# Inverse square roots and mask sigmoids by logarithm and exponential on ScalarE instead of powers on GpSimd

**Trace summary.** How to read it: one execution, slowest core, us unless ns; L and a number is a source line. 1 busy time by engine, 2 the same in 40 slices (tenths; PEclk the granted TensorE clock), 3 DMA queues, 4 the chain that set the end, 5 groups by cost and what they waited for, 6 DMA issues and landing times.

```text
span 615.6 us, 18280 instructions
## 1 busy us (share of the span) xinstructions
PE 528.9 (86%) x7930; PEld 394.2 (64%) x7930; DVE 336.9 (55%) x507; ACT 344.2 (56%) x594; POOL 88.9 (14%) x71
## 2 busy tenths in 40 slices
PE   3799999999939999999999999989688898787730
PEld 1379998999727666766766666756556566565530
DVE  5731005100163676767677675467775867676543
ACT  1243334322356888877877877575575667555311
POOL 0000000000000001011001101114151515144143
PEclk9889999999978999999999999899998998779675
DMA  9899984580000000000000000000010110102102
GB/s 347 338 312 411 407 332 167 220 314 12 3 1 3 2 2 4 4 2 2 3 4 3 2 3 2 3 2 2 3 37 2 69 49 23 70 2 105 68 34 102
DMA packets 13418, 53.41 MB, mean 87 GB/s; under 512 B 2200, under 2 KB 2584, under 8 KB 9248
## 3 DMA queue, kind: packets, MB, share of 16 engines
q1 hardware_dynamic: 13200, 52.18, 22.3%
q10 hardware_dynamic: 144, 0.13, 0.1%
HBM read 43.92 MB, written 8.39 MB: 85 GB/s over the span
## 4 chain that ended last, share of the span: by engine, by line
PE 58%; POOL 11%; ACT 9%; DVE 8%; issue 7%; DMA 3%; SPq 1%; POOLq 1%; ACTq 0%; DVEq 0%
PE psum L734 9%; PE psum L745 9%; POOL small L329 9%; PE psum L860 8%; PE psum L837 7%; PE psum L811 7%; PE psum L869 4%; PE psum L674 3%; PE psum L791 3%; DMA cst<-in_consts 3%; ACT g_sb L473 2%; DVE arena L1212 2%; PE psum L897 2%; ACT arena L459 2%; PE psum L816 1%
## 5 line engine op out<-in xcount | busy, mean ns | idle before, releaser
L329 POOL TENSOR_TENSOR small<-small,cst 128x8 f32<-128x8 f32 (+1 forms) x24 | 73.6, 3068 | 512.4 <-ACT small L507 374.4
L860 PEld LDWEIGHTS psum<-s_src,g_sb 128*64 128x64 f32 x2560 | 84.8, 145 | 33.8 <-issue 22.1
L1122 DVE TENSOR_TENSOR st<-arena 128x576 f32<-128x576 f32 x128 | 90.9, 752 | 8.6 <-PE psum L816 8.5
L860 PE MATMUL psum<-s_src,g_sb 128*64 128x64 f32 x2560 | 93.8, 232 | 0.0
L837 PE MATMUL psum<-c2w,out 64*64 64x320 f32 x1024 | 91.0, 473 | 0.0
L473 ACT ACTIVATE g_sb<-psum 128x640 f32<-128x640 f32 x128 | 84.0, 713 | 2.3 <-PE psum L837 2.0
L811 PE MATMUL psum<-cst,st 128*128 128x128 f32 x512 | 72.4, 286 | 7.9 <-DVE st L1122 5.1
L811 PEld LDWEIGHTS psum<-cst,st 128*128 128x128 f32 x512 | 56.9, 144 | 34.2 <-issue 24.6
L465 ACT ACTIVATE s_src<-psum 128x1152 f32<-128x1152 f32 x64 | 72.3, 1129 | 11.0 <-PE psum L816 11.0
L403 ACT ACTIVATE s_src<-psum,b 128x128 f32<-128x128 f32 x128 | 36.6, 368 | 67.7 <-PE psum L734 67.7
L734 PEld LDWEIGHTS psum<-st,arena 128*128 128x128 f32 x512 | 59.5, 192 | 0.9 <-issue 0.2
(11 more groups left out here) (140 smaller groups left out, 591.1 us busy)
## 6 DMA issues: line engine op xcount, KB each, us to landing
arena<-in_w SPq DMA_DIRECT2D x32, 1024.0 KB, 10.0
x<-in_x SPq DMA_DIRECT2D x16, 512.0 KB, 10.1
out_y<-x SPq DMA_DIRECT2D x16, 512.0 KB, 3.1
c2w<-in_c2w SPq DMA_DIRECT2D x1, 640.0 KB, 14.0
cst<-in_consts SPq DMA_DIRECT2D x1, 433.0 KB, 16.5
offw<-in_offw SPq DMA_DIRECT2D x2, 144.0 KB, 14.1
c3w<-in_c3w SPq DMA_DIRECT2D x2, 128.0 KB, 14.4
c1w<-in_c1w ACTq DMA_DIRECT2D x1, 128.0 KB, 3.9
```

Source lines behind the costliest of these rows:

```text
L329: return po.tensor_tensor(r, v, cst[:, C_ROOT:C_ROOT + 1].broadcast_to([P, n]), ALU.pow)
L860: ins = mm(bank[5][h * CB:(h + 1) * CB, c:c + PIX], g_sb[:, n % 2, i, h, j * CB:(j + 1) * CB], s_src[:, n % 2, chunk, i * PIX:(i + 1) * PI ...
L1122: dv.tensor_tensor(st[:, 2 * (n % 2) + h, :].rearrange("p (k a b) -> p k a b", k=TAPS, a=IMG_H), spread(hats[:, w % 4, h, q, 1], 3, full), ...
```

**Old kernel.**

| what | value |
|---|---|
| time, median of 3 | 615.06 us (612.42 to 617.26) |
| profiled execution: time, span | 617.42 us, 615.6 us |
| busy PE, DVE, ACT, POOL | 528.9, 336.9, 344.2, 88.9 us |
| POOL power (L329), 24 times | 73.6 us busy, 3068 ns mean |
| share of the chain of waits: PE, POOL, ACT, DVE | 58%, 11%, 9%, 8% |
| mask sigmoid (L448), 16 times | 4.6 us busy, 289 ns each |
| table loads of ScalarE | 8 of 1283 ns |

**Reference program.**

```python
# layers 0 and 1: mixture of experts on the pooled image
x_norm = (x_pool - mu) / sqrt(var + EPS) * gamma + beta
combine = top-2 softmax gates of x_norm @ wg.T + bg
h = silu(einsum('bd,ehd->beh', x_norm, w1) + b1)
x = x + einsum('bed,be->bd', einsum('beh,edh->bed', h, w2) + b2, combine)
# layers 2 and 3: bottleneck with a deformable 3x3 convolution
o = relu(norm1(conv1x1(x)))                       # 256 -> 64 channels
off_x, off_y, m = split(conv3x3(o) + off_b)       # 9 taps each
mask = sigmoid(m)
o = relu(norm2(deform_conv3x3(o, off_x, off_y, mask, w2)))
x = relu(norm3(conv1x1(o)) + x)                   # 64 -> 256 channels
# layer 2: batch norm with given statistics
# layer 3: group norm, (xg - mean) * rsqrt(var + eps), 32 groups, per image
```

**Modification.** GpSimd's power is gone. The three group-norm roots and the layer-norm and batch-norm roots are exp(-0.5 ln(v)) on ScalarE, each followed by a Newton step, which for the layer and batch norms replaces a square root, a reciprocal and a Newton step. The mask is 1/(1 + e^-m): ScalarE takes the exponential, GpSimd adds one, ScalarE forms exp(-ln(d)), and GpSimd refines that in three operations. The table set is loaded by hand: the one with both functions at the start and after each expert layer, the silu set before each expert loop. TensorE's last waits are moved to the semaphore of the finished root.

```diff
@@ gpsimd
-            def root(v, r, n):
-                return po.tensor_tensor(r, v, cst[:, C_ROOT:C_ROOT + 1].broadcast_to([P, n]), ALU.pow)
-            def root1(t):
-                po.wait_ge(LB.f_ve, t + 1)
-                root(small[:, R_F + 3, 0:8], small[:, R_F + 4, 0:8], 8).then_inc(LB.f_sd, 1)
-            def root2(t):
-                po.wait_ge(LB.g_ve, t + 1)
-                root(small[:, R_G + 3, 0:8], small[:, R_G + 4, 0:8], 8).then_inc(LB.g_sd, 1)
+            def denominators(w):
+                po.wait_ge(e_ready, w + 1)
+                po.tensor_scalar(ed[:, w % 2, 1], ed[:, w % 2, 0], 1e38, 1.0, ALU.min, ALU.add).then_inc(den_ready, 1)
+            def masks(w):
+                po.wait_ge(y_ready, w + 1)
+                m = mask[:, w % 2].rearrange("p a k -> p (a k)")
+                step(po.tensor_tensor(ed[:, w % 2, 0], m, ed[:, w % 2, 1], ALU.mult))
+                step(po.tensor_scalar(ed[:, w % 2, 0], ed[:, w % 2, 0], -1.0, 2.0, ALU.mult, ALU.add))
+                po.tensor_tensor(m, m, ed[:, w % 2, 0], ALU.mult).then_inc(mask_ready, 1)
             def scales3(t):
                 po.wait_ge(LB.z_ve, t + 1)
+                po.wait_ge(LB.z_sd, t + 1)
...
-                step(root(v, r, 32))
+            for w in range(2):
+                denominators(w)
+                masks(w)
             for v in range(len(VISITS) + 1):
-                if tile_of(v - 1, 1) is not None:
-                    root2(tile_of(v - 1, 1))
+                if 2 <= v + 1 < len(VISITS):
+                    masks(v + 1)
+                if v + 2 < len(VISITS):
+                    denominators(v + 2)
                 if tile_of(v - 2, 1) is not None:
                     scales3(tile_of(v - 2, 1))
-                if tile_of(v - 2, 0) is not None:
-                    root1(tile_of(v - 2, 0))
-            po.wait_ge(LB.z_ve, TILES)
-            root(small[:, R_Z + 1, 0:32], small[:, R_Z + 2, 0:32], 32).then_inc(LB.z_sd, 1)
@@ scalar
+            act.preload_act_table_set("natural_log_exp_and_others")
...
-            def table(function):
-                act.activation(gcol[:, 4:5], cst[:, C_ID:C_ID + 1], function)
+            def table(name):
+                act.preload_act_table_set(name)
...
-                act.activation(rs[:, 1, :], rs[:, 0, :], ACT.Sqrt).then_inc(sd_ready, 1)
+                step(act.activation(rs[:, 3, :], rs[:, 0, :], ACT.Ln))
+                act.activation(rs[:, 1, :], rs[:, 3, :], ACT.Exp, scale=-0.5).then_inc(sd_ready, 1)
...
-                table(ACT.Silu)
+                table("silu_and_others")
...
+                table("natural_log_exp_and_others")
...
-                act.activation(mask[:, w % 2], om_t[...], ACT.Sigmoid).then_inc(mask_ready, 1)
+            def mask_exp(w):
+                act.wait_ge(om_t_ready, w + 1)
+                act.activation(ed[:, w % 2, 0]..., om_t[...], ACT.Exp, scale=-1.0).then_inc(e_ready, 1)
+            def mask_root(w):
+                act.wait_ge(den_ready, w + 1)
+                if w >= 2:
+                    act.wait_ge(masked, w - 1)
+                m = mask[:, w % 2].rearrange("p a k -> p (a k)")
+                step(act.activation(m, ed[:, w % 2, 1], ACT.Ln))
+                act.activation(m, m, ACT.Exp, scale=-1.0).then_inc(y_ready, 1)
...
+            def inverse(var, ve, ln, r, ve_done, root_done):
+                act.activation(ve, var, ACT.Identity, bias=eps).then_inc(ve_done, 1)
+                step(act.activation(ln, var, ACT.Ln, bias=eps))
+                act.activation(r, ln, ACT.Exp, scale=-0.5).then_inc(root_done, 1)
...
-                act.activation(small[:, R_Z + 1, 0:32], bank[2][:, S_VAR3:S_VAR3 + 32], ACT.Identity,
-                               bias=eps).then_inc(LB.z_ve, 1)
+                inverse(bank[2][:, S_VAR3:S_VAR3 + 32], small[:, R_Z + 1, 0:32], small[:, R_Z + 4, 0:32],
+                        small[:, R_Z + 2, 0:32], LB.z_ve, LB.z_sd)
...
                 if q == 0:
...
                         distances(v + 1)
+                        mask_root(v + 1)
...
                 if q == 3:
                     if v + 2 < len(VISITS):
-                        sigmoid(v + 2)
+                        mask_exp(v + 2)
@@ tensor, after the last step
-            pe.wait_ge(LB.z_ve, l6)
+            pe.wait_ge(LB.z_sd, l6)
...
-            pe.wait_ge(LB.g_ve, TILES)
+            pe.wait_ge(LB.g_sd, TILES)
...
-            pe.wait_ge(LB.z_ve, l7)
+            pe.wait_ge(LB.z_sd, l7)
@@ vector
-            def newton(link, v, s, a, b):
-                link(dv.reciprocal(a, s))
-                link(dv.scalar_tensor_tensor(b, a, -0.5, a, ALU.mult, ALU.mult))
+            def refine(link, v, r, a, b):
+                link(dv.scalar_tensor_tensor(b, r, -0.5, r, ALU.mult, ALU.mult))
                 link(dv.tensor_tensor(b, b, v, ALU.mult))
-                link(dv.scalar_tensor_tensor(a, b, 1.5, a, ALU.add, ALU.mult))
+                link(dv.scalar_tensor_tensor(a, b, 1.5, r, ALU.add, ALU.mult))
```

More of the change, by code:

```diff
@@ L51 @@
 C_EPS = C_TRI + E * E
-C_ROOT = C_EPS + 1
-C_END = C_ROOT + 1
+C_END = C_EPS + 1
 S_MEAN2, S_VAR2, S_MEAN3, S_VAR3, S_MEAN1, S_VAR1, S_OM = 128, 136, 144, 176, 208, 216, 256
@@ L78, in constant_table @@
     t[:, C_EPS] = EPS
-    t[:, C_ROOT] = -0.5
     t[:, C_LN:C_LN + P] = 1.0 / D
@@ L186, in build_program @@
         xc1 = rest[:, 14 * N:15 * N]
+        ed = rest[:, 15 * N:15 * N + 4 * HAT].rearrange("p (r e n) -> p r e n", r=2, e=2)
         h_t = s_src[:, :, :, :].rearrange("p a j n -> p (a j n)")[:, 0:2 * HID].rearrange(
@@ L245, in build_program @@
             sem(n) for n in ("st_ready", "t_done", "s_ready", "g_done", "g_ready", "f_done"))
-        off_done, om_ready, om_t_done, om_t_ready, mask_ready, d_ready, abs_ready, hat_ready, masked = (
-            sem(n) for n in ("off_done", "om_ready", "om_t_done", "om_t_ready", "mask_ready", "d_ready",
+        off_done, om_ready, om_t_done, om_t_ready, e_ready, den_ready, y_ready, mask_ready, d_ready, abs_ready, hat_ready, masked = (
+            sem(n) for n in ("off_done", "om_ready", "om_t_done", "om_t_ready", "e_ready", "den_ready", "y_ready", "mask_ready", "d_ready",
                              "abs_ready", "hat_ready", "masked"))
@@ L379, in _ @@
             act.wait_ge(ld_cst, 16)
-            def table(function):
-                act.activation(gcol[:, 4:5], cst[:, C_ID:C_ID + 1], function)
+            def table(name):
+                act.preload_act_table_set(name)
             def mixture(l):
-                if l == 0:
-                    table(ACT.Sqrt)
                 act.wait_ge(ve_ready, l + 1)
-                act.activation(rs[:, 1, :], rs[:, 0, :], ACT.Sqrt).then_inc(sd_ready, 1)
+                step(act.activation(rs[:, 3, :], rs[:, 0, :], ACT.Ln))
+                act.activation(rs[:, 1, :], rs[:, 3, :], ACT.Exp, scale=-0.5).then_inc(sd_ready, 1)
                 if l == 0:
@@ L414, in _ @@
                     act.wait_ge(bn_var, 2)
-                    act.activation(bn[:, 16:20], bn[:, 0:4], ACT.Sqrt).then_inc(bn_sd, 1)
+                    step(act.activation(bn[:, 4:8], bn[:, 0:4], ACT.Ln))
+                    act.activation(bn[:, 16:20], bn[:, 4:8], ACT.Exp, scale=-0.5).then_inc(bn_sd, 1)
             act.wait_ge(ld_par, par_loaded)
@@ L442, in om_copy @@
                                ACT.Copy).then_inc(om_t_ready, 1)
-            def sigmoid(w):
+            def mask_exp(w):
                 act.wait_ge(om_t_ready, w + 1)
+                act.activation(ed[:, w % 2, 0].rearrange("p (a k) -> p a k", k=TAPS),
+                               om_t[:, w % 2, :, :, 2 * TAPS:3 * TAPS].rearrange("p h q c -> p (h q) c"),
+                               ACT.Exp, scale=-1.0).then_inc(e_ready, 1)
+            def mask_root(w):
+                act.wait_ge(den_ready, w + 1)
                 if w >= 2:
                     act.wait_ge(masked, w - 1)
-                act.activation(mask[:, w % 2], om_t[:, w % 2, :, :, 2 * TAPS:3 * TAPS].rearrange("p h q c -> p (h q) c"),
-                               ACT.Sigmoid).then_inc(mask_ready, 1)
+                m = mask[:, w % 2].rearrange("p a k -> p (a k)")
+                step(act.activation(m, ed[:, w % 2, 1], ACT.Ln))
+                act.activation(m, m, ACT.Exp, scale=-1.0).then_inc(y_ready, 1)
             def distances(w):
@@ L503, in square1 @@
                 act.activation(xc1, out1[:, t * N:(t + 1) * N], ACT.Square).then_inc(LB.f_sq, 1)
+            def inverse(var, ve, ln, r, ve_done, root_done):
+                act.activation(ve, var, ACT.Identity, bias=eps).then_inc(ve_done, 1)
+                step(act.activation(ln, var, ACT.Ln, bias=eps))
+                act.activation(r, ln, ACT.Exp, scale=-0.5).then_inc(root_done, 1)
             def variance1(t):
                 act.wait_ge(LB.f_var, t + 1)
-                act.activation(small[:, R_F + 3, 0:8], bank[2][:, S_VAR1:S_VAR1 + 8], ACT.Identity, bias=eps).then_inc(LB.f_ve, 1)
```

(31 more changed lines are left out.)

**After the run.** Faster: a run takes 3.2% less time than it did.

The changed kernel takes 594.60 us (median of 4, 593.87 to 596.14) against 614.38 us in the same comparison: ratio 0.968, 95% interval 0.963 to 0.972.

A forecast was written before the change was run, and what follows sets the result against it. From 423 us on no engine was taken to be full; the chain of waits through GpSimd's power was the bound. Steady visits, tail, earlier layer and table loads: 615 - 12 - 13 + 3 - 1 = 592 us, range 584 to 603.

The forecast's parts named there:

- the tail: From 559 us on: three 32-wide powers and one 8-wide lie in series with idle engines; 15 us, of which 13 counted.
- the steady visits: Group-normalised layer from 423 us: GpSimd's powers leave the chain; 2.3 us for each of four visits, 3 for one: 12 us.
- the earlier layer: Layer where TensorE is busy 210.26 of 215.00 us: ScalarE gets about 0.7 us more per visit; 3 us lost.
- The mask in front of the scales: Tiles 0 to 3: scales wait for mask exponential and denominator, so the 5.3 us gain shrinks to about 2 us.
- TensorE as the limit: Steady visits: TensorE is busy 22.95 of 26.22 us, so about 3 us is the most a visit can give.
- Table loads: Expert stage: two exponential table loads of 1.28 us before the gates go, mostly hidden behind weight loading; 1 us gained.

**Why the prediction was right, and where its reasons failed.**

The time was forecast at 592 us in a range of 584 to 603, and 594.6 was measured. The direction and the tail stood; the reason given for the steady visits of the last layer did not. Some of the nearness is luck: the steady visits gave less than forecast and the earlier layer lost more, while the stretch between them and the tail gave more. In what follows, the five steady visits run from the first to the sixth copy of a 32-wide variance, and the last three stretches from there to the end; their lengths are those of one profiled execution of each kernel.

**Main cause of the measured 20 us.** Two powers left GpSimd, and each was worth about the same. The 32-wide power of the third norm counted in the tail: with it back on GpSimd for all tiles, the last three stretches grew by 12.6 us and the steady visits by 0.4. The 8-wide power of the second norm counted in the steady visits: with it alone back, the kernel took 604.4 us against 591.2. (Both were measured on a kernel whose mask is e^-m, which leaves out the sigmoid, to keep mask work out.) Against them stand the mask, 3.4 us (594.6 against 591.2 without it), and the first norm's root, about 3.8 us (604.4 against 600.5 with its power back as well; their ranges overlap, and 2.6 us of it lie where this norm is made). By medians the 32-wide power is worth 15.3 us (606.5 against 591.2); 15.3 + 13.2 - 3.4 - 3.8 = 21.3, and 19.8 was measured. The sum leaves out how these parts act on one another: with all three powers back and the mask by logarithm and exponential, the kernel took 626.5 us, 11 us more than the kernel before on the same chip.

**The steady visits, forecast 12 us less.** The prediction took the 32-wide power of 5.96 us on the chain of waits, priced its removal at 5.3 us per tile, cut that to about 2 for the mask work in front, and priced the 8-wide one at 1.0; it counted 2.3 us for most visits without saying how the two add up to that. The five visits gave 7.8 us. Another 3.2 us came in the stretch ahead of them, for which nothing was forecast: 11.0 together, near the figure and for the wrong reason. The visit at 480 us, from which the prediction was read, didn't get shorter at all (26.22 us before, 26.77 after). The 32-wide power is worth 0.4 us in five visits (126.9 against 126.5): in the kernel before, VectorE waited for its scales 2.0 us in five waits. The 8-wide one, of 1.7 us, is worth 9.6 us in them (136.1 against 126.5) and 2.9 ahead of them. The step that failed is reading the length of an item on the chain as its price.

**Why 1.7 us cost that much.** It delays the tile on its way through VectorE and ScalarE back to TensorE, and it is paid twice. With that power alone back, TensorE was idle 4.2 us longer over five visits (ahead of the sums for the third norm's means alone 10.0 us instead of 5.2), and it was busy 113.5 instead of 108.1 us with the same work, at a mean granted clock of 0.89 instead of 0.93. In the first visit its wait grew from 0.25 to 2.62 us; behind it the clock was 0.62 to 0.69, a mix of the levels 1.2 and 2.4 GHz, and 16 matmuls took 2.34 us instead of 1.24. The price is a mean: by visits it ran from -0.2 to 4.0 us. The kernel before and after show the same pair, 0.89 and 0.93, and 113.9 and 107.9 us. The Trainium skill, TensorE: Matmul & The Clock Gate, section Part 1: The HAM clock gate, What's actually happening, says that the default state is throttled and that activity releases it. The trace agrees in the large: the full layer-2 stretch of the changed kernel has 0.99, its five visits with waits 0.93. That the single wait put the slow stretch at the end of the visit is argued from its place, not tested.

**The mask in front of the scales, forecast to shrink 5.3 us to about 2 in four visits.** The prediction let the scales wait for the mask exponential and the denominator ahead of them on GpSimd, and charged that wait. Wrong: with the denominator moved behind the scales the five visits took 127.0 us against 127.5 and the kernel 596.6 against 594.6. In the visit at 476 us the scales are ready at 482.09 and VectorE reads them at 485.17.

**TensorE as the limit of about 3 us per visit.** No visit gave more than 2.6 us, but nothing shows that TensorE was the reason: in the changed kernel's visit at 476 us it is busy 22.95 of 26.77 us and so still idle for 3.8. Its busy time is no fixed floor either, as it goes with the clock.

**The tail, forecast 13 us.** Three 32-wide powers and one 8-wide one were taken to lie in series with idle engines. Right: 14.1 us by the stretches. With the three 32-wide powers alone put back, the kernel took 605.9 us against 594.6, 11.3 more. Two of them gave 5.1 us each, more than the 4.7 priced. The first of the three gave nothing in that run, where a faster TensorE clock hid VectorE's 2.6 us of waiting, and 2.4 us in the run with all eight back. The second norm's power adds 1.8 us in these stretches.

**The loss in the earlier layer, forecast 3 us.** 5.2 us were measured (3.1 in the layer-2 stretch, 2.1 at its start), and most of the loss was not due to the work blamed. The prediction took the mask's extra 0.7 us per visit. With that work gone, the layer-2 stretch stayed at 177.2 us (176.9 with it, 173.8 in the kernel before), and its start got 0.9 us shorter. With the first norm's root back on GpSimd, mask work in place, it was 174.3. That root's two activations stand on ScalarE right ahead of the evacuations that TensorE waits for, and its wait grew from 0.3 to 0.7 us per visit; the mask's stand elsewhere and cost nothing in the visits. Behind the evacuations they free TensorE and stall VectorE by 4.5 us instead, and nothing is won (596.6 us).

**Table loads, forecast 1 us.** There are 5 of ScalarE's table loads instead of 8. The Trainium skill, ScalarE: Activation LUTs, section What ACT_TABLE_LOAD costs, gives about 1283 ns for the load; the trace agrees, at 1283 ns. Whether any of it reached the time is open: that first stretch varies more between kernels than the 1.4 us it shrank by.

**What to carry to other kernels.**

The chain of waits says what came last, not by how much. Before pricing an item on it, look at how long the engine behind it really waited, and what work it had in the meantime: here 5.96 us on the chain were worth 0.1 us per visit, and 1.7 us were worth 2, though VectorE had waited only 1.6 us for them: its wait showed which power mattered, not the whole price. Where TensorE's clock swings between its levels, a short wait on its way can be paid again in slower matmuls. When work moves to another engine, its place in that engine's order decides more than its length: two small activations ahead of an evacuation cost 0.4 us per visit, two longer ones elsewhere in the visit cost none there.

**What was not expected of the hardware.**

- GpSimd's power is slow for its size: 1.6 to 2.2 us for 8 elements per partition, 5.4 to 6.0 us for 32. ScalarE's logarithm and exponential of 32 elements take 0.28 and 0.23 us and follow each other within 0.31 us. The Trainium skill, ScalarE: Activation LUTs, section What ACT_TABLE_LOAD costs, gives 186 ns + 0.833 ns per element for an activation with immediates; for the mask's 72 elements that is an estimate of 246 ns, and the trace has means of 263 to 283 for the mask's three activations.
- GpSimd's one mask addition (128x72) took from 0.45 to 1.47 us in the changed kernel, 0.89 us on average. What stretches it was not tried.
- A kernel's time can fail to grow when work is put back: with the 32-wide power back in the last three tiles, the first of the three stretches was 20.3 us against 20.5, because its last matmuls ran at a granted clock of 0.99 instead of 0.66 and took 3.3 us instead of 6.2.
